# Products with the keys made one pair of steps ahead, and low-rank weights in 32-row tiles

### Which function is being tuned?

```python
sx = shift(xa) - xa                          # xa: layer norm of x
t = tanh((xa + sx * maa_x) @ maa_w1).reshape(B, L, 5, 32)
m = einsum('blfd,fdc->blfc', t, maa_w2)      # five mixes of rank 32
xw, xk, xv, xr, xg = (xa + sx * (maa_f + m_f) for each f)
w = exp(-exp(time_decay + tanh(xw @ decay_w1) @ decay_w2))   # rank 64
r, k, v, g = xr @ Wr.T, xk @ Wk.T, xv @ Wv.T, silu(xg @ Wg.T)
def step(s, k_l, v_l, w_l, r_l):             # 32 heads, state 16x16 each
    a = k_l[..., :, None] * v_l[..., None, :]
    out = einsum('bhs,bhst->bht', r_l, faaaa * a + s)
    return a + w_l[..., None] * s, out
```

### What does the change do?

Three things are changed. The product of a pair is issued before the odd scan of the pair before it, into one of two tiles instead of one. The low-rank weights `w2`, `dw2` and their inputs are addressed as 32-row tiles (64 rows for the decay), where before every mix multiplied all 128 rows with zeros in the unused ones. The mixes for the decay and for the key alternate in the list of events, where before four of the one came ahead of four of the other; the two zero-filled input tiles and their memsets go.

```diff
-            + mix_units(item, DECAY) + mix_units(item, KEY) + [("rank", item)] + ...
+            + [u for pair in zip(mix_units(item, DECAY), mix_units(item, KEY)) for u in pair] + [("rank", item)] + ...
...
-        w2 = sb("rw_w2", [P, NF, C])
+        w2 = sb("rw_w2", [P, 2, C])
...
-        kvb = sb("rw_kv", [P, 2, L])
+        kvb = sb("rw_kv", [P, 2, 2, L])
...
-                pe_.matmul(ps, w2[:, f, c * P:(c + 1) * P], (tm if f < 4 else tmb)[:, :], start=True,
+                rows = slice(DD, DD + DM) if f == GATE else slice(DM * f, DM * f + DM)
+                pe_.matmul(ps, w2[rows, f // 4, c * P:(c + 1) * P], (dT if f == GATE else tm)[rows, :], start=True,
                            stop=True).then_inc(sem["ring_mm"], 1)
...
-                pe_.matmul(ps, dw2[:, c * P:(c + 1) * P], dT[:, :], start=True, stop=True)...
+                pe_.matmul(ps, dw2[0:DD, c * P:(c + 1) * P], dT[0:DD, :], start=True, stop=True)...
...
+            def key_products(pair):
+                item, g, j = pair * 2 // NREC, pair * 2 // RS % CT, pair * 2 % RS
+                if j == 0:
+                    dve_.wait_ge(sem["ring_act"], counts("ring_act", "gemm", item, W_K, g))
+                if pair >= 2:
+                    dve_.wait_ge(sem["state_ready"], counts("state_ready", pair * 2 - 3))
+                dve_.wait_ge(sem["spread_mm"], counts("spread_mm", pair))
+                dve_.tensor_tensor(
+                    kvb[:, pair % 2, :, :], psum[:, pair % 2 * 2 * BANK:(pair % 2 + 1) * 2 * BANK].rearrange("p (a l) -> p a l", a=2),
+                    sides[item % 2]["key"][:, g, :].unsqueeze(1).broadcast_to([P, 2, L]), ALU.mult).then_inc(sem["kv_ready"], 1)
+
             def recur(T):
                 item, g, j = T // NREC, T // RS % CT, T % RS
-                side = sides[item % 2]
+                pair = T // 2
+                if T == 0:
+                    key_products(0)
+                if T % 2 == 1 and T + 1 < ITEMS * NREC:
+                    key_products(pair + 1)
+                if j == 0:
+                    dve_.wait_ge(sem["decay_ready"], counts("decay_ready", "decay", item, g))
                 if T % 2 == 0:
-                    pair = T // 2
-                    if j == 0:
-                        dve_.wait_ge(sem["ring_act"], counts("ring_act", "gemm", item, W_K, g))
-                        dve_.wait_ge(sem["decay_ready"], counts("decay_ready", "decay", item, g))
-                    if T:
-                        dve_.wait_ge(sem["state_ready"], counts("state_ready", T - 1))
-                    dve_.wait_ge(sem["spread_mm"], counts("spread_mm", pair))
-                    dve_.tensor_tensor(
-                        kvb[:, :, :], psum[...], side["key"][...], ALU.mult).then_inc(sem["kv_ready"], 1)
                     dve_.wait_ge(sem["kv_ready"], counts("kv_ready", pair))
...
-                dve_.tensor_tensor_scan(S[:, T % SLOTS, 1:L + 1], side["decay"][:, g, :], kvb[:, T % 2, :],
+                dve_.tensor_tensor_scan(S[:, T % SLOTS, 1:L + 1], sides[item % 2]["decay"][:, g, :], kvb[:, pair % 2, T % 2, :],
```

More of the change, by code:

```diff
@@ L567, in front_units @@
     return (turn_units("front", item) + xx_units(item) + [("lora", item, 0), ("lora", item, 1)]
-            + mix_units(item, DECAY) + mix_units(item, KEY) + [("rank", item)] + mix_units(item, VALUE)
+            + [u for pair in zip(mix_units(item, DECAY), mix_units(item, KEY)) for u in pair] + [("rank", item)] + mix_units(item, VALUE)
             + [("decay", item, c) for c in range(CT)] + gemm_units(item, W_K) + mix_units(item, RECEPT)
@@ L828, in rwkv @@
         tm = sb("rw_tm", [P, L])
-        tmb = sb("rw_tmb", [P, L])
         dT = sb("rw_dT", [P, L])
         S = sb("rw_S", [P, SLOTS, L + 1])
-        kvb = sb("rw_kv", [P, 2, L])
+        kvb = sb("rw_kv", [P, 2, 2, L])
         ta = sb("rw_ta", [P, L])
@@ L906, in setup @@
             chain.step(dve_.scalar_tensor_tensor(centre[:, :], centre[:, :], -1.0 / RS, ident[:, :], ALU.mult, ALU.add))
-            chain.step(dve_.memset(tmb[:, :], 0.0))
-            chain.step(dve_.memset(exponent[:, :], -0.5))
-            dve_.memset(dT[:, :], 0.0).then_inc(sem["own_ready"], 1)
+            dve_.memset(exponent[:, :], -0.5).then_inc(sem["own_ready"], 1)
         def sp():
@@ L1097, in decay @@
                     pe_.wait_ge(sem["ring_act"], counts("ring_act", "rank", item))
-                pe_.matmul(ps, dw2[:, c * P:(c + 1) * P], dT[:, :], start=True, stop=True).then_inc(sem["ring_mm"], 1)
+                pe_.matmul(ps, dw2[0:DD, c * P:(c + 1) * P], dT[0:DD, :], start=True, stop=True).then_inc(sem["ring_mm"], 1)
             for e in events:
@@ L1137, in late_norm @@
                     dve_.tensor_tensor(xw[:, m, :], xw[:, m, :], gamma, ALU.mult).then_inc(sem["late_scaled"], 1)
+            def key_products(pair):
[8 more added lines that the diff above has]
+                    sides[item % 2]["key"][:, g, :].unsqueeze(1).broadcast_to([P, 2, L]), ALU.mult).then_inc(sem["kv_ready"], 1)
             def recur(T):
                 item, g, j = T // NREC, T // RS % CT, T % RS
-                side = sides[item % 2]
-                if T % 2 == 0:
-                    pair = T // 2
-                    if j == 0:
-                        dve_.wait_ge(sem["ring_act"], counts("ring_act", "gemm", item, W_K, g))
-                        dve_.wait_ge(sem["decay_ready"], counts("decay_ready", "decay", item, g))
-                    if T:
-                        dve_.wait_ge(sem["state_ready"], counts("state_ready", T - 1))
-                    dve_.wait_ge(sem["spread_mm"], counts("spread_mm", pair))
-                    dve_.tensor_tensor(
-                        kvb[:, :, :], psum[:, pair % 2 * 2 * BANK:(pair % 2 + 1) * 2 * BANK].rearrange("p (a l) -> p a l", a=2),
-                        side["key"][:, g, :].unsqueeze(1).broadcast_to([P, 2, L]), ALU.mult).then_inc(sem["kv_ready"], 1)
+                pair = T // 2
[5 more added lines that the diff above has]
+                    dve_.wait_ge(sem["decay_ready"], counts("decay_ready", "decay", item, g))
+                if T % 2 == 0:
                     dve_.wait_ge(sem["kv_ready"], counts("kv_ready", pair))
@@ L1384, in split, with small_tile @@
                                 ACT.Copy).then_inc(sem["high_ready"], 1)
-            def small_tile(e, dst, rows_of, func):
+            def small_tile(e, dst, rows_of):
                 act_.wait_ge(sem["ring_mm"], counts("ring_mm", *e))
-                act_.activation(dst[0:rows_of, :], bank[5 + counts.tile[e] % 3][0:rows_of, :],
-                                func).then_inc(sem["ring_act"], 1)
+                act_.activation(dst, bank[5 + counts.tile[e] % 3][0:rows_of, :], ACT.Tanh).then_inc(sem["ring_act"], 1)
             def decay(e):
@@ L1417, in act @@
                 elif e[0] == "lora":
-                    small_tile(e, *((tm, P) if e[2] == 0 else (tmb, DM)), ACT.Tanh)
+                    small_tile(e, *((tm[:, :], P) if e[2] == 0 else (dT[DD:DD + DM, :], DM)))
                 elif e[0] == "rank":
-                    small_tile(e, dT, DD, ACT.Tanh)
+                    small_tile(e, dT[0:DD, :], DD)
                 elif e[0] == "decay":
@@ L2076, in lay_out @@
         both["w1"].append(w_tiles(a[p + "maa_w1"].reshape(C, NF, DM)[:, order].reshape(C, NF * DM)))
-        w2 = np.zeros((P, NF, C), np.float32)
+        w2 = np.zeros((P, 2, C), np.float32)
         for f in range(NF):
-            w2[DM * f % P:DM * f % P + DM, f] = a[p + "maa_w2"][order[f]]
+            row = DD if f == GATE else DM * f
+            w2[row:row + DM, f // 4] = a[p + "maa_w2"][order[f]]
         both["w2"].append(w2)
```

### What does the profiler show before the change?

One profiled execution on the slowest core, in us unless ns is written; L12 is line 12 of the kernel. 1 busy time (PEld: TensorE's weight loads), 2 busy tenths in 40 slices (PEclk: granted clock), 3 DMA queues, 4 the chain that ended last, 5 costly groups with the idle time before them and its releaser, 6 DMA issues. The chain is left out here.

```text
span 4414.0 us, 45406 instructions
## 1 busy us (share of the span) xinstructions
PE 3817.7 (86%) x15488; PEld 1822.0 (41%) x15488; DVE 2834.7 (64%) x4140; ACT 1528.9 (35%) x3143; POOL 1730.1 (39%) x1471
## 2 busy tenths in 40 slices
PE   6989889778888979888788977689899999999988
PEld 3544445333333433333333432335444544544543
DVE  4776868559887778787887788517605812831760
ACT  5765858212222212222222211115413611731550
POOL 1020110258767667585767676422103202301310
PEclk9999999889898979889898977799999999999999
DMA  5041331211011110201111110143213113212311
GB/s 143 11 93 28 75 57 28 78 43 38 20 39 58 67 57 29 77 19 43 53 39 57 48 48 19 48 180 75 70 45 105 48 62 111 65 48 94 78 41 38
DMA packets 89494, 262.11 MB, mean 59 GB/s; under 512 B 14256, under 2 KB 37680, under 8 KB 72240
## 3 DMA queue, kind: packets, MB, share of 16 engines
q1 hardware_dynamic: 68816, 212.25, 15.1%
q0 software_dynamic: 18432, 37.77, 3.7%
q10 hardware_dynamic: 2016, 9.19, 0.6%
HBM read 209.36 MB, written 49.81 MB: 59 GB/s over the span
## 5 line engine op out<-in xcount | busy, mean ns | idle before, releaser
L1441 POOL TENSOR_TENSOR rw_S<-rw_S,rw_recept 128x512 f32<-128x512 f32 x512 | 774.2, 1523 | 440.5 <-DVE rw_S L1156 431.0
L1156 DVE TENSOR_TENSOR_SCAN rw_S<-rw_decay,rw_s,rw_kv 128x512 f32<-128x512 f32 x512 | 840.0, 1661 | 9.1
L1064 PE MATMUL psum<-rw_xf,rw_w 128*128 128x512 f32 x1280 | 591.4, 611 | 5.5 <-DVE rw_xf L1219 4.7
L988 PE MATMUL psum<-rw_value_parts,rw_pick 32*128 32x512 f32 x1024 | 214.3, 501 | 237.7 <-DVE rw_kv L1150 232.7
L480 ACT ACTIVATE l_p<-l_nz,l_nmax 128x512 f32<-128x512 f32 x512 | 365.8, 717 | 63.7 <-DVE l_nmax L423 62.3
L1951 ACT ACTIVATE l_p<-l_nz,l_nmax 128x1024 f32<-128x1024 f32 x256 | 294.5, 1150 | 261.1 <-DVE l_nmax L1867 251.4
L1064 PEld LDWEIGHTS psum<-rw_xf,rw_w 128*128 128x128 f32 x1280 | 241.6, 195 | 317.4 <-issue 309.0
L301 PE MATMUL psum<-ident,l_p 128*128 128x128 f32 x2048 | 324.2, 283 | 47.8 <-ACT l_pT L469 44.1
L1723 PE MATMUL psum<-ident,l_p 128*128 128x128 f32 x2048 | 318.0, 287 | 40.4 <-ACT l_wv L1941 15.6
L423 DVE CUSTOM_DVE_ANT_0 l_nz<-psum,l_mask 128x512 f32<-128x512 f32 x512 | 331.2, 683 | 11.9 <-PE psum L311 8.3
L301 PEld LDWEIGHTS psum<-ident,l_p 128*128 128x128 f32 x2048 | 243.9, 143 | 201.7 <-ACT l_pT L469 114.9
(11 more groups left out here) (215 smaller groups left out, 6049.5 us busy)
## 6 DMA issues: line engine op xcount, KB each, us to landing
rw_w<-in_rw_w SPq DMA_DIRECT2D x64, 1024.0 KB, 4.8
l_stack<-k_parts POOLq DMA_DIRECT2D x192, 128.0 KB, 2.6
rows<-x_scratch SPq DMA_DIRECT2D x16, 1024.0 KB, 4.8
k_parts<-l_parts SPq DMA_DIRECT2D x32, 512.0 KB, 2.7
l_part<-in_l_m SPq DMA_DIRECT2D x32, 512.0 KB, 3.3
l_qs<-q_parts SPq DMA_DIRECT2D x96, 128.0 KB, 4.5
l_stack<-q_parts POOLq DMA_DIRECT2D x192, 64.0 KB, 2.4
x_scratch<-rows SPq DMA_DIRECT2D x9, 1024.0 KB, 5.5
```

Of the source, the lines that this page charges most:

```text
L988: mm = pe_.matmul(bank[pair % 2 * 2 + jj % 2], pick[rows, jj // 4, :], value_parts[rows, g % 2, part, :], start=part == 0, stop=part == 1)
L1064: mm = pe_.matmul(ps, weight[:, k, m * P:(m + 1) * P], x[:, k, :], start=k == 0, stop=k == CT - 1)
L1156: dve_.tensor_tensor_scan(S[:, T % SLOTS, 1:L + 1], side["decay"][:, g, :], kvb[:, T % 2, :], s0[:, item % B, g, j:j + 1], ALU.mult, ALU.a ...
L1441: pool_.tensor_tensor(S[:, T % SLOTS, 0:L], S[:, T % SLOTS, 0:L], sides[item % 2]["recept"][:, g, :], ALU.mult).then_inc(sem["rS_ready"], 1)
```

### How fast was the old version?

| | us |
|---|---|
| median of 3 runs | 4415.56 |
| lowest and highest | 4415.46, 4417.91 |
| the profiled execution, its span | 4415.84, 4414.0 |
| PE (TensorE matmul) busy over the span | 3817.7 |
| DVE (VectorE) busy over the span | 2834.7 |
| POOL (GpSimd) busy over the span | 1730.1 |
| ACT (ScalarE) busy over the span | 1528.9 |
| the products run, first and last start | 935.3 to 2802.8 |

### Faster or slower?

New time over old: 1.0142, so slower.

The changed kernel takes 4477.86 us (median of 4 runs, 4476.93 to 4481.46) against 4415.51 us for the kernel before: a ratio of 1.0142, with an interval of 1.0127 to 1.0157. It is 62 us slower. The profiled execution took 4481.46 us, its span 4479.7 us; the mean granted clock of TensorE over the span went from 0.923 to 0.899.

The account below looks back on a forecast made before the run. The prediction took the recurrent stage (1869 us) as bound by TensorE and VectorE holding each other up. From 4415.6 us it took 40 for earlier products and 10 for mixes, about 4365 us, range 4290 to 4420 us.

Parts of the forecast that it names:

- The step that failed: Low-rank mixes: 32-row mixes stream as many columns as before, only alternating ones in different rows can overlap; perhaps 10 us gained.
- The wait of 29.3 us for mixes "in all": VectorE's waits for mixes, put at 29.3 us in all, of which perhaps 10 us would go.
- 40 us were expected: Recurrent stage: products and the release of two PSUM banks come one scan earlier, removing 40 us of TensorE's 232.7 us wait.
- The first half of the mechanism: Recurrent stage: earlier products free PSUM banks some 2 to 3 us sooner, so TensorE waits less for products.
- the sixth that was forecast: About a sixth of TensorE's 232.7 us wait for products goes, before the ring of three banks takes over as limit.
- the sum: Whole kernel: 4415.6 less 40 for earlier products and 10 for mixes, about 4365 us.
- VectorE's two largest waits: Recurrent stage: VectorE's waits for results of TensorE, 106.9 and 78.0 us, which more lead for TensorE should shorten.
- its danger: Moved mixes delay the rank matmul, so VectorE waits for spreads behind long runs of matmuls; part of the slower case.
- The strongest way to end slower: Product needs its spread about one step earlier and mixes delay the rank matmul; 0.15 us a pair gives 4455 us.

### Why was the prediction wrong?

The change had three parts, and the runs price each as a step from the kernel before to the changed one. The products ahead (VectorE's multiplications with the keys of the values that TensorE spreads over the partitions, issued a scan earlier) gain 11.8 us, with an interval of 8 to 18: alone they took 4403.1 us, for 4414.9. The alternating order of the mixes (the low-rank matmuls with `w2`) for the decay and the key costs 26.9 us: added to the products it took 4430.1 us. The 32-row tiles cost 47.8 us: added to both they gave the measured 4477.9 us. These steps lie end to end, so that they add up to the loss is no check of them, and a part has another price in other company: the tiles alone cost 92 us.

The main cause of the loss is the 32-row tiles, through TensorE's clock. With full zero-padded rows put back, and all else as changed, the kernel took 47.8 us less; with the 32-row tiles alone the kernel before went to 4507.0 us, 92 us slower. In that run five mixes in the front of the first item (the matmuls ahead of its steps) took 7.85 us, for 4.56 us with full rows, at a granted clock of 0.50 (1.2 GHz) for 1.00 (2.4 GHz). Over the recurrent stage the clock follows the rows in all six kernels: 0.87 to 0.88 in the three with full rows, 0.82 to 0.84 in the three with 32-row tiles, and the stage's 5200 or so matmul instructions were busy for 1588 to 1608 us in the former and 1650 to 1687 us in the latter. The Trainium skill ("TensorE: Matmul & The Clock Gate", "HAM oscillation — how this bites in real kernels") lays falls of the clock to idle gaps. The trace shows such a fall too, in a gap of 4.08 us before the rank matmul (`xw @ decay_w1`) in the kernel with full rows put back; but with the tiles alone the clock fell from 0.99 to 0.50 in the decay matmuls (with `dw2`) while TensorE was busy for 12.00 of 12.00 us around the fall, and there the measurement decides.

Point by point:

- The step that failed: "the 32-row mixes stream as many columns as before, so only alternating ones in different rows can overlap", from which came a gain of 10 us. What it says of the columns and the overlap is borne out: a mix instruction of 32 rows took 587 ns (median) and one of 128 rows 592, and three alternating mixes took 1.95 us, for 2.81. But the step priced the matmuls at an unchanged clock, and left out that with few rows they would lose it for themselves and for the full matmuls right behind them: with the tiles alone the untouched rank matmul took 5.02 us behind the mixes in the first front, for 3.62. In the changed kernel the mixes were busy for 150.8 us in all, for 152.9 before, so there the overlap made up for the clock; the loss is beside them, in the decay matmuls (54.1 for 30.5 us), the rank matmuls (46.5 for 29.1), the matmuls with the large weights (620.7 for 591.4) and the spreads (230.4 for 214.3); the other two parts of the change have a share in these. Instead of gaining 10 us the tiles cost 48. The wait of 29.3 us for mixes "in all", of which the 10 us were to come, left out the first front: over the whole span it was 65.1 us.
- The products ahead: 40 us were expected, 11.8 measured. The first half of the mechanism was right: TensorE's wait for products fell from 232.7 to 154.4 us, twice the sixth that was forecast. But the sum took a wait of TensorE as time of the kernel. With the products alone TensorE's idle time in all fell by 17 us, not 78, as it waited longer elsewhere, and its matmuls were busy for 8 us more; VectorE waited 34.3 us for spreads before its products, where it waited for none. Of VectorE's two largest waits, which more lead was to shorten, one fell from 78.0 to 62.1 us and the other rose from 106.9 to 112.4.
- The alternating order: the prediction named its danger, that the moved mixes delay the rank matmul, but gave it no price in the sum. It costs 27 us with full rows and 26 with 32. The trace shows it at that matmul: with full rows, the gap before it in the first front is 4.08 us with the alternating order and 0.77 without, and over all eight items the rank matmuls were busy for 41.1 us, for 29.1, and TensorE idled 10.4 us before them, for 1.2. That is 21 us of TensorE's time. In the event list the rank matmul comes one or two steps later in the other items, because the planner keeps four steps between the last decay mix and it; that these 21 us make up the kernel's 27 was not measured by itself.
- The strongest way to end slower was to be the product's wait for its spread, some 40 us. It grew to 80.1 us in the changed kernel, but with the products alone it was 34.3 us in a kernel that was faster, and with full rows put back in the changed kernel 40.3 us: half of the wait is where the slower TensorE shows, and it is not the main cause.

What stays open: why the 32-row tiles cost 92 us without the products ahead and 48 with them. The runs show that with the products ahead TensorE waits 86 us less for them in kernels with the tiles, but it waits 78 us less in those with full rows too, so that alone does not settle it. Open too is whether the spreads, 1024 matmul instructions of 32 rows in every kernel here, also lower the clock: no run changed them. And no run parted the mixes of 32 rows from the decay matmuls of 64.

### What carries over to other kernels?

Cutting zero rows out of a matmul did not make it shorter here, and made its neighbours slower: read the granted clock in the stretches where the smaller matmuls stand, beside their busy time. When two engines wait for each other, a shorter wait of one is worth only what the other then gets: 78 us less waiting of TensorE were worth 12 us here. And measure the parts of a change apart; the part that gained here was hidden under two that lost.

### What did the runs show of the hardware?

TensorE's granted clock fell from 2.4 to 1.2 GHz in runs of matmuls with 32 rows (mixes, right behind an idle time of 0.91 us) and with 64 rows (decay, while the engine was busy all the time), and stayed at 2.4 GHz in the same runs of 128 rows with zero weights in the unused ones, behind idle times of 0.68 to 1.01 us. This is the front of the first item; over all eight items a decay instruction took 610 to 722 ns on average in the three kernels with 128 rows, and 809 to 1067 in the three with 64. In the kernel with the 32-row tiles alone the clock rose again during the rank matmul, which has 128 rows: the next four mixes took 3.70 us, as at full speed, and in the decay after them it fell once more (0.99, then 0.50). With full rows and the alternating order it fell while TensorE idled for 4.08 us. 32-row matmuls in different rows do overlap, 1.95 us for three alternating mixes instead of 2.81, as the Trainium skill says of tiles ("TensorEngine Tiling (Array Packing)", "Key Properties": different tiles can execute in parallel).
